# VectorE's order at the start of an expert stage, and bias products of three rows

### What does this kernel compute?

```python
logits = (x_flat @ Wr + br) / max(ROUTER_TEMP, 1e-06)
probs = jax.nn.softmax(logits, axis=-1)
topk_w, topk_idx = jax.lax.top_k(probs, TOP_K)
topk_w = topk_w / jnp.clip(jnp.sum(topk_w, axis=-1, keepdims=True), 1e-09)
h = jnp.einsum('nc,ech->neh', x_flat, W1) + b1
h = _layernorm(h, g1, be1)
h = jax.nn.gelu(h, approximate=False)
expert_out = jnp.einsum('neh,eho->neo', h, W2) + b2
sel = jnp.take_along_axis(expert_out, topk_idx[:, :, None], axis=1)
y_flat = jnp.sum(sel * topk_w[:, :, None], axis=1)
```

### What does the change do?

VectorE's eight splits of the second weights move from places ahead of the first moments (-20, -16, ... 8) to places 9, 14, ... 44, between the moments and norms of the first units; the first owners (which row and weight a token's result gets) move from place 6 to 46, and each later group of owners by as much. The bias products read three rows of the ones and of the biases, where they read 128 with zeros below the third; the two memsets of the bias rows go, and with them the wait of their loads.

```diff
-    "dve": {"split": (-20, 4, E // 2), "owners": (6, 128, 9), "moments": (8, 16, NU), "norm": (24, 16, NU), "low": (57, 16, NU)},
+    "dve": {"split": (9, 5, E // 2), "owners": (46, 128, 9), "moments": (8, 16, NU), "norm": (24, 16, NU), "low": (57, 16, NU)},
...
-        b_zero, b_in = [sem(f"b_zero{k}") for k in range(2)], [sem(f"brow_in{k}") for k in range(2)]
+        b_in = [sem(f"brow_in{k}") for k in range(2)]
...
             def load_biases(k):
-                sp.wait_ge(b_zero[k], 1)
...
         def _(pool):
-            pool.memset(brow[:, 1].rearrange("p e c -> p (e c)").bitcast(F32), 0.0).then_inc(b_zero[1], 1)
...
-                    mm(o, ones3[:], brow[:, which, bass.ds(e, 1), :].rearrange("p e n -> p (e n)"), start=True, stop=False)
+                    mm(o, ones3[0:3, :], brow[0:3, which, bass.ds(e, 1), :].rearrange("p e n -> p (e n)"), start=True, stop=False)
...
         def _(dve):
             c, v = Chain(dve, chain, 4), nc.vector
-            v.memset(brow[:, 0].rearrange("p e c -> p (e c)").bitcast(F32), 0.0).then_inc(b_zero[0], 1)
```

### What did one profiled run look like?

How to read it: one execution, slowest core, us unless ns; L and a number is a source line. 1 busy time by engine, 2 the same in 40 slices (tenths; PEclk the granted TensorE clock), 3 DMA queues, 4 the chain that set the end, 5 groups by cost and what they waited for, 6 DMA issues and landing times. The chain is left out here.

```text
span 1017.1 us, 30168 instructions
## 1 busy us (share of the span) xinstructions
PE 829.1 (82%) x10661; PEld 585.7 (58%) x10661; DVE 813.5 (80%) x1765; ACT 662.5 (65%) x1343; POOL 553.8 (54%) x497
## 2 busy tenths in 40 slices
PE   0799998999999897798999988629999999999000
PEld 0355565556666554455566556428999999997000
DVE  5888998999878998988998986257777877876265
ACT  2678886787688674567878785137777877778000
POOL 4545454555311221668886687415888888878100
PEclk9899999999899998799999999668999999999655
DMA  6535669886755480425765564486898888982599
GB/s 190 149 106 107 175 144 200 224 154 173 210 115 139 96 241 1 125 76 189 209 197 161 181 208 149 124 242 128 182 184 193 184 195 179 182 163 82 190 420 381
DMA packets 251835, 176.68 MB, mean 174 GB/s; under 512 B 171695, under 2 KB 231573, under 8 KB 251686
## 3 DMA queue, kind: packets, MB, share of 16 engines
q1 hardware_dynamic: 235180, 128.33, 52.8%
q0 software_dynamic: 13056, 33.84, 10.0%
q10 hardware_dynamic: 3456, 12.58, 3.1%
HBM read 60.85 MB, written 80.30 MB: 139 GB/s over the span
## 5 line engine op out<-in xcount | busy, mean ns | idle before, releaser
L597 DVE SCALAR_TENSOR_TENSOR acc<-pre,taps,acc 128x512 f32<-128x512 f32 x288 | 242.9, 884 | 3.8 <-ACT acc L844 3.7
L1088 POOL DMA_INDIRECT xsort<-xpair,slots x128 | 136.7, 1068 | 62.5 <-issue 61.7
L1432 POOL DMA_INDIRECT y_tok<-ys,dest x144 | 146.7, 1019 | 39.6 <-issue 35.3
L1141 PE MATMUL bank<-early,wh 128*128 128x512 f16 x512 | 152.9, 387 | 9.0 <-DVE both_x L616 4.1
L1507 ACT ACTIVATE gl<-tb,be,g 128x128 f32<-128x128 f32 x288 | 108.5, 457 | 49.9 <-PE tb L1474 49.8
L668 DVE TENSOR_TENSOR sc<-sbank,causal 128x512 f32<-128x512 f32 x128 | 87.6, 684 | 32.5 <-ACT sc L911 24.7
L1199 PEld LDWEIGHTS sbank<-qt,km 32*128 32x128 f32 x2048 | 72.2, 190 | 60.9 <-issue 32.1
L1199 PE MATMUL sbank<-qt,km 32*128 32x128 f32 (+1 forms) x2048 | 90.3, 287 | 19.8 <-DVE sc L668 16.6
L911 ACT ACTIVATE sc<-sbank 128x256 f32<-128x256 f32 x128 | 49.3, 385 | 85.1 <-PE sbank L1199 82.6
L1558 DVE BATCH_NORM_STATS2 st<-hb 128x6 f32<-128x256 f32 x144 | 54.9, 423 | 45.8 <-PE hb L1455 45.0
L1281 PE MATMUL bank<-wo,og 128*128 128x256 f32 x256 | 67.8, 423 | 18.3 <-DVE vp L654 15.5
(11 more groups left out here) (202 smaller groups left out, 2072.1 us busy)
## 6 DMA issues: line engine op xcount, KB each, us to landing
xsort<-blank SPq DMA_DIRECT2D x16, 1170.0 KB, 8.4
early<-in_x SPq DMA_DIRECT2D x16, 512.0 KB, 3.9
xrows_hl<-early SPq DMA_DIRECT2D x16, 512.0 KB, 3.3
xa<-in_x SPq DMA_DIRECT2D x16, 512.0 KB
attn_rows<-at SPq DMA_DIRECT2D x16, 512.0 KB
xpair<-xrows_hl SPq DMA_DIRECT2D x16, 512.0 KB, 6.7
resident<-attn_rows SPq DMA_DIRECT2D x16, 512.0 KB, 5.2
y<-y_tok SPq DMA_DIRECT2D x16, 512.0 KB
```

What stands on the lines that cost most here:

```text
L597: ins = v.scalar_tensor_tensor(out=y, in0=pre[:, blk, :, j:j + P], scalar=taps[:, blk, j:j + 1], in1=y, op0=ALU.mult, op1=ALU.add)
L1088: pool.indirect_dma_start(out=xsort, out_offset=bass.IndirectOffsetOnAxis(ap=slots[:, s, g * B + b:g * B + b + 1], axis=0), in_=xpair[g % ...
L1141: last = mm(bank(name, i)[:], w[:, m, h, o * P:(o + 1) * P], x[:, part + h, :], start=n == 0, stop=n == 5)
L1432: pool.indirect_dma_start(out=y_tok, out_offset=bass.IndirectOffsetOnAxis(ap=dest[:, 2 * u + k:2 * u + k + 1], axis=0), in_=ys[u % 4][:, k ...
```

### How fast was the old version?

| what | value |
|---|---|
| median of 3 runs | 1016.39 us (1015.63 to 1016.94) |
| the profiled execution's own time | 1018.89 us |
| its span | 1017.1 us, mean granted TensorE clock 0.923 |
| PE busy | 829.1 us (82%), 10661 matmuls |
| DVE busy | 813.5 us (80%) |
| ACT busy | 662.5 us (65%) |
| POOL busy | 553.8 us (54%) |
| the bias products, L1451 | 144 into hb and 144 into yb, median 273 ns each |
| memset of the bias rows, DVE L1530 | 1765 ns, at 663.6 us |
| memset of the bias rows, POOL L1419 | 1805 ns, at 663.1 us |

### Did it help?

New time over old: 1.0466, so slower.

The changed kernel takes 1063.9 us, median of 9 runs, beside 1016.99 us for the kernel before (10 runs): 1.0466 times as long, 95% interval 1.0440 to 1.0492, 47 us slower. The forecast was 1062 us in a range of 1035 to 1078.

The account below looks back on a forecast made before the run. The prediction took TensorE to bound the expert stage's steady part. From 1016.4 us it took 7 off for the start and added 53 for 288 three-row bias products: 1062 us, range 1035 to 1078.

Parts of the forecast that it names:

- TensorE sets the pace of the stage and carries a loss to the end: Expert stage's steady part: TensorE is the limit, 80.00 of 80 us busy; what it gains or loses reaches the end.
- The price of a bias product: Steady part: each three-row bias product takes 0.17 to 0.20 us; 288 of them cost 49 to 58 us, say 53.
- The start: Expert stage's start: two waits of about 3 us replace TensorE's 13.07, a memset of 1.77 us goes; together 7 us off.
- The sum: Whole kernel: 1016.4 us less 7 at the start plus 53 for bias products gives 1062 us.
- The way to the other side: Bias products: three rows cost nothing, without leaving full-array shape or with weights loading ahead; 1009 us; faster by over 0.2%: 0.18.

### Why was the prediction right in its direction and size, and which terms were off?

**The main cause: changing the shape of the matmul, 576 times on the engine that sets the pace.** Each of the 288 bias products became a product of three rows between products of 128. That costs about 0.1 us going in and 0.1 us coming back: 0.42 us from full matmul to full matmul across a bias product, where it was 0.22. In the rows the weights of the first matmul of another shape are not loaded ahead; whether the 0.1 us is this late load or something else that comes with the change is not separated by these runs. The three rows alone, with the old order, took 1.0555 times as long as the kernel before (56 us more), and the stretch of steady work, from the first to the last bias product of the second layer, was 300.3 us in place of 244.9. With the same number of three-row products set side by side in pairs, so that the shape changes half as often, the kernel took 1037.77 us against 1063.9. With 96 rows in place of three, the new order and the memsets kept, it took 1011.19 us, against 1013.35 for the new order with all 128 rows. The Trainium skill (TensorEngine Tiling (Array Packing), Key Properties) says that a change of the tiling mode, not merely of the tile, drains TensorE; the rows agree that the cost comes with the change and not with the short product.

**That TensorE sets the pace of the stage and carries a loss to the end: right.** In the window from 720 to 800 us its busy time was 80.00 us before and after, and it did 595 matmuls where it had done 735. VectorE, ScalarE and GpSimd had fewer busy microseconds there, and the loss reached the end in full: 55.4 us in the stretch, less 8.2 us at the start, is 47.2, and 46.9 were measured (45.6 between the two profiled executions).

**The price of a bias product: near, at the upper end.** The forecast read it from attention, where a change from 128 rows to 32 showed 0.10 us and the way back some 0.07, hence 0.17 to 0.20 us for both and 53 us in the sum for all 288. The way back costs 0.10 as well, 0.20 us for both, and the term measured 55.4 us over the 278 bias products in the stretch. The 0.07 was a misreading that happened to do little harm. It took the full matmul at 416.10 to start 0.18 us after the last float32 matmul of 64 columns, and 0.11 us for the pace; in the trace that last one starts at 415.90, 0.20 us ahead, and the four last of its group start within 0.02 us of each other, so 0.11 us is not their pace and no price can be read there. A gap between two matmuls of one kind would have been the better ruler.

**The start: 7 us forecast, 8.2 in the trace, and put together differently.** The forecast had two waits of about 3 us left before TensorE's flips, of the 13.07. The changed kernel has one, of 3.8 us, while the new order with bias products of 128 rows keeps four waits of 8.7 us in sum. So the three-row products fill time that TensorE would have waited: they cost more themselves, and the granted clock from 668 to 684 us is 0.71 with them and 0.80 with the order alone, which stretches the other products too. By the traces the order is worth 5.7 us and the three rows with their earlier bias load 2.6 us, of which 2.0 are the memset no longer waited for, where the forecast's sum gave both together 7. By the run times the order alone is worth less, 3.3 us (about 1.6 to 5.0), and the order with 96 rows 5.0 (3.4 to 6.7); what it is worth to a microsecond isn't settled by these runs, and the difference is a twentieth of the result.

**The sum: nearer than its terms, by luck.** The loss was forecast 2.4 us too small and the gain 1.2 us too small, so the two misses partly cancel, and 1062 stands 1.9 us from the measured 1063.9.

**The way to the other side did not happen.** It was that a three-row product is issued without leaving the full-array shape, or its weights still load ahead, at 1009 us. That is what a product of 96 rows does (1011.19 us): its weights load ahead and the pace stays at 0.11 us. With three rows they do not.

### What carries over to other kernels?

Where matmuls with all 128 rows run back to back, a product of three rows in between is dearer than a full one padded with zeros: here the zeros cost two memsets ahead of the bias loads, which put the first bias product off by 2.0 us once, and the three rows cost 0.20 us in each of the 278 places of the steady stretch. Ninety-six rows were as good as 128; between 3 and 96 nothing was measured. If short products can't be avoided, put them next to each other, so that the shape changes once for many. To see such a loss in a profile, compare the number of matmuls in an equal window and the distance between starts, and look whether each weight load starts a full step ahead of its own matmul (0.11 us here) or only with it (0.01); the matmuls' busy share (100% both times) and their own durations (273 against 278 ns) show nothing, while the busy time of the weight loads falls (72.72 to 52.80 us in 80).

### What did the runs show of the hardware that was not expected?

The weight load of three rows takes about as long as that of 96 or 128, medians 90, 98 and 98 ns (the rows of the kernel after, of that with 96 rows, and of the kernel before):

```profile
L1449 PEld LDWEIGHTS yb<-brow,ones x144: 90/90/91, 687.2 to 987.5; 3*128 3x128 f16 x144
L1451 PEld LDWEIGHTS yb<-brow,ones x144: 95/98/103, 687.2 to 933.4; 96*128 96x128 f16 x144
L1451 PEld LDWEIGHTS yb<-brow,ones x144: 95/98/98, 695.8 to 940.7; 128*128 128x128 f16 x144
```

The Trainium skill (TensorE: Matmul & The Clock Gate, Step-by-step: what each phase is for) says that its time goes by the columns and not by the rows; these rows nearly agree.

The cost of a change of shape is the same in both directions, 0.10 us in and 0.10 out at full clock, though the one load is of three rows and the other of 128. At the half clock of the stage's start (granted clock 0.50 from 667 to 668 us in the kernel after) it is larger for a whole bias product:

```profile
667.05 0.42 PE L1453 MATMUL hb<-early 128*128 x1
667.40 0.39 PE L1449 MATMUL hb<-brow,ones 3*128 x1
667.72 0.39 PE L1451 MATMUL hb<-early 128*128 x1
```

From full matmul to full matmul it takes 0.67 us, where two steps of 0.21 us, the distance of full matmuls at this clock (666.41 to 666.62), make 0.43, so 0.24 and not 0.20.
